# Expert blocks of a macaron layer: weights as the moving operand and a transposed hidden tile, in place of staged stationary weights

## The chip, the cores and the metric

The kernel runs on one core of one Trainium2 chip. The metric is the device time of one launch in microseconds (us). Of the kernel before, three runs gave 1513.58, 1514.3 and 1515.4 us, so its time is the median, 1514.3 us.

## The reference

4096 tokens of width 256 pass through three parts in float32: half a mixture-of-experts layer, an attention part (local in segments of 64, and global over the segment means), and the same half expert layer again.

```python
x = x + 0.5 * ffn(layernorm(x))
x = x + attn(layernorm(x))
x = x + 0.5 * ffn(layernorm(x))      # the same weights as the first

# ffn: 32 experts, each token goes to 6 of them (I = 128), and to a shared expert
combine[t, e] = normalised score of the 6 chosen experts, times 2.5
def expert_step(acc, inp):
    gu, dn, c = inp                  # gu: [2*128, 256], dn: [256, 128]
    g = xf @ gu[:I].T
    u = xf @ gu[I:].T
    o = jax.nn.silu(g) * u @ dn.T
    return (acc + c[:, None] * o, None)
```

## The kernel before, in words

All weights stay in SBUF: `wgu` holds gate and up weights of all 32 experts as [128, 2, 32*256], with the input width split over partitions and two halves `c`; `wdn` holds the down weights as [128, 32*256]. The launch goes through these stages, each written out by hand for every engine: routing (norm, gate, ranks, and token rows scattered into lists by expert in DRAM), a table of blocks, the expert blocks, the sum of the six answers of each token, attention with the second routing between its steps, a second table, the expert blocks again, and the combine with the shared expert.

**The expert blocks** are the stage that the change touches. There are NB = 224 blocks in a launch of the stage, and the stage runs twice (448 blocks). A block is 128 token rows of one expert; which expert is known only at run time, from the table `itab`, which an engine reads into a register. A block carries, beside its 256 token values, a weight and a destination for each of its rows. On its way a block `n` passes:

- SP loads it: `blk[:, n % 4]` from `dispatch_rows` (L485).
- DVE `pick(n)`: two instructions (L1654) pick weight `wcol` and destination `dcol` for the block's expert.
- TensorE `tx(n)`: two transposes of the token rows (L782), and ScalarE copies them to `xbt[:, n % 2]` (L1218).
- ScalarE `stage(n)` copies the expert's 128x512 gate and up weights to a fixed place, `staged[:, n % 2]` (L1226, in the trace `ans<-wgu`, since `staged` lies in the buffer `ans`). The stationary operand of a matmul is then read from that place.
- TensorE, gate and up: four matmuls with `staged` stationary and the 128 tokens of `xbt` moving. The result has the hidden width on the partitions and tokens along the row. It is a float32 matmul, and the trace has two instructions for each, so eight.
- ScalarE `silu` (L1232), then DVE multiplies with the up half and writes `hb` (L1665). `hb` has the hidden width on its partitions, and so serves as the stationary operand of the next matmul as it is.
- TensorE, down: one matmul with `hb` stationary and 256 columns of `wdn` moving, at an address computed from the expert's register (two instructions in the trace).
- DVE computes the row's destination `didx` (L1671), multiplies the result by `wcol` and writes `yb` (L1674), and POOL scatters it to `answers` (L630).

TensorE takes these in a fixed order. Its step `n` is: gate and up of block n, down of block n-2, transposes of block n+2, and the register load of the expert of block n-1 (L808). Steps come four to a turn of a loop, since buffers repeat by two and by four. The helper `mm` records every matmul at L669; the helper `positive` records its waits at L51. The waits on the path are `s.staged` and `s.xt` ahead of gate and up (L790, L791), `s.h` and `s.y` ahead of down, and `s.ld` ahead of the transposes.

DVE's step `n` is: `hb` of block n, `didx` and `yb` of block n-2, `pick` of block n+2. The pick waits until `yb` of block n-2 is written (`s.y`), since that one reads the `wcol` column that the pick writes. ScalarE's step `n` is: silu of block n, stage and copy of block n+2, register load.

Of the kernel before, what the change touches and what calls it, by code (L numbers as in the profile page):

```python
# [10 lines left out]
ALU = mybir.AluOpType  # L11
ACT = mybir.ActivationFunctionType
X_AXIS = mybir.AxisListType.X

P = 128
D = 256
KC = D // P
T = 4096
NT = T // P
E = 32  # L20
I = 128
# [19 lines left out]
NB = 224  # L41
# [5 lines left out]
def positive(eng, sem, value):  # L47

    if isinstance(value, int) and value <= 0:
        return  # L50
    eng.wait_ge(sem, value)  # L51
# [58 lines left out]
def build(nc, x_in, gate_t, gate_bias, wgu_in, wdn_in, wsg_in, wsu_in, wsd_in,  # L110
          wi_l, bi_l, wo_l, bo_l, wi_g, bi_g, wo_g, bo_g, out):
    ctx = ExitStack()
    with ctx:
        def sb(name, shape, dt=F32):
            return ctx.enter_context(nc.sbuf_tensor(name, shape, dt))

        def sem(name):
# [80 lines left out]
        xbt = sb("xbt", [P, 2, D])  # L198
        sg = sb("sg", [P, 2, I])
        hb = sb("hb", [P, 2, I])  # L200
        yb = sb("yb", [P, 4, D])
        picked = sb("picked", [P, 2, E])
        wcol = sb("wcol", [P, 4])
# [26 lines left out]

        diag_twice = flat[:, E * E:E * E + 2 * P].rearrange("p (h b) -> p h b", h=2)
        skip = flat[:, E * E + 2 * P:E * E + 4 * P]
        staged = flat[:, E * E + 4 * P:E * E + 4 * P + 2 * KC * 2 * I].rearrange(
            "p (j c i) -> p j c i", j=2, c=KC)
        at = [0]

        def share(*shape):
# [90 lines left out]
        class ExpertSems:  # L328
            def __init__(self, n):
                self.n = n  # L330
                s = lambda name: sem(f"{name}_{n}")
                self.cnt = s("tb_diag")
                self.bc = s("tb_bc")
                self.tab = s("tb_tab")
                self.ld = [s(f"ex_ld{q}") for q in range(4)]
                self.tx = s("ex_tx")
                self.xt = s("ex_xt")
                self.pick = s("ex_pick")
                self.staged = s("ex_staged")
                self.gu = s("ex_gu")  # L340
                self.sg = s("ex_sg")
                self.h = s("ex_h")
                self.d = s("ex_d")
                self.y = s("ex_y")
                self.take = s("ex_take")
                self.scat = [s(f"ex_scat{q}") for q in range(4)]
# [321 lines left out]
        def mm(out_, lhs, rhs, start=True, stop=True):  # L668
            return nc.tensor.matmul(out_, lhs, rhs, start=start, stop=stop)  # L669
# [97 lines left out]
                m = mm(ps[:, 1, h * P:(h + 1) * P], ones[:], diag_twice[:, h, :])  # L767
            m.then_inc(s.bc, 1)

        TX, GU, DN = 0, 2, 6  # L770

        def pe_experts(pe, s):

            expert = [pe.alloc_register(f"expert{j}_{s.n}") for j in range(2)]
            pe.wait_ge(s.tab, 1)
            pe.wait_ge(ld_exp, 16 * 3 * (NT // 2))

            def tx(n, q):

                pe.wait_ge(s.ld[q], 16 * (n // 4 + 1) if isinstance(n, int) else n * 4 + (16 - 4 * q))  # L780
                for c in range(KC):
                    m = pe.transpose(ps[:, TX + q % 2, c * P:(c + 1) * P], blk[:, q, c * P:(c + 1) * P], ident[:])  # L782
                m.then_inc(s.tx, 1)

            def step(n, q, m=None):
                j = q % 2
                if m is None or n < NB:
                    pe.wait_ge(s.staged, n + 1)  # L790
                    pe.wait_ge(s.xt, n + 1)  # L791

                    for half in range(2):
                        for c in range(KC):
                            g = mm(ps[:, GU + q, half * P:(half + 1) * P],
                                   staged[:, j, c, half * I:(half + 1) * I],
                                   xbt[:, j, c * P:(c + 1) * P], start=(c == 0), stop=(c == KC - 1))
                    g.then_inc(s.gu, 1)
                if m is None or n >= 2:
                    e = pe.snap(expert[j], min_val=0, max_val=E - 1)  # L800
                    pe.wait_ge(s.h, n - 1)
                    positive(pe, s.y, n - 3)
                    mm(ps[:, DN + j, 0:D], hb[:, j, :], wdn[:, bass.ds(e * D, D)]).then_inc(s.d, 1)
                if m is None or n + 2 < NB:
                    tx(n + 2, (q + 2) % 4)

                if m is None or 1 <= n < NB + 1:
                    pe.reg_load(expert[1 - j], itab[0:1, bass.ds(n - 1, 1)])  # L808

            tx(0, 0)  # L810
            tx(1, 1)
            return step
# [401 lines left out]
        def act_experts(act, s):  # L1214
            def xt_copy(n, j):
                act.wait_ge(s.tx, n + 1)
                positive(act, s.gu, n - 1)
                act.copy(xbt[:, j, :], ps[:, TX + j, 0:D]).then_inc(s.xt, 1)  # L1218

            expert = [act.alloc_register(f"staged_expert{j}_{s.n}") for j in range(2)]  # L1220


            def stage(n, j):
                e = act.snap(expert[j], min_val=0, max_val=E - 1)
                positive(act, s.gu, n - 1)
                act.copy(staged[:, j, :, :], wgu[:, :, bass.ds(e * (2 * I), 2 * I)]).then_inc(s.staged, 1)  # L1226

            def step(n, q, m=None):
                j = q % 2
                act.wait_ge(s.gu, n + 1)  # L1230
                positive(act, s.h, n - 1)
                act.activation(sg[:, j, :], ps[:, GU + q, 0:P], ACT.Silu).then_inc(s.sg, 1)  # L1232
                if m is None or n + 2 < NB:
                    stage(n + 2, j)
                    xt_copy(n + 2, j)
                if m is None or n + 3 < NB:
                    act.reg_load(expert[1 - j], itab[0:1, bass.ds(n + 3, 1)])

            act.wait_ge(s.tab, 1)
            act.wait_ge(ld_exp, 16 * 3 * (NT // 2))  # L1240
            for j in range(2):
                act.reg_load(expert[j], itab[0:1, j:j + 1])
            xt_copy(0, 0)
            stage(0, 0)
            xt_copy(1, 1)
            stage(1, 1)
            act.reg_load(expert[0], itab[0:1, 2:3])
            for n in range(4):
                step(n, n, m=0)
            with act.Fori(1, NB // 4 - 1) as g:  # L1250
                for q in range(4):
                    step(g * 4 + q, q)
            for n in range(NB - 4, NB):
                step(n, n % 4, m=0)

        def act_combine(act, s):
            def body(i, j):
# [385 lines left out]
        def v_experts(v, st, s):  # L1643
            start = st.base + st.n
            st.rebase(start)

            def pick(n, q):

                v.wait_ge(s.ld[q], 16 * (n // 4 + 1) if isinstance(n, int) else n * 4 + (16 - 4 * q))

                positive(v, s.pick, n * 2)
                positive(v, s.y, n - 3)
                for k, (col, out_) in enumerate(((COL_W, wcol), (COL_DEST, dcol))):
                    v.scalar_tensor_tensor(  # L1654
                        out=picked[:, k, :], in0=iota_e[:], scalar=etab[:, bass.ds(n, 1)],
                        in1=blk[:, q, col:col + E], op0=ALU.is_equal, op1=ALU.mult,
                        accum_out=out_[:, q:q + 1]).then_inc(s.pick, 1)

            def step(n, q, m=None):
                j = q % 2  # L1660
                if m is None or n < NB:

                    v.wait_ge(s.sg, n + 1)
                    positive(v, s.d, n - 1)
                    v.tensor_tensor(hb[:, j, :], ps[:, GU + q, P:2 * P], sg[:, j, :], ALU.mult).then_inc(s.h, 1)  # L1665
                if m is None or n >= 2:

                    k = (q + 2) % 4
                    positive(v, s.scat[k],
                             16 * ((n - 2) // 4) if isinstance(n, int) else n * 4 - (8 + 4 * k))  # L1670
                    st.did(v.tensor_tensor(didx[:, k:k + 1], dcol[:, k:k + 1], skip[:, bass.ds(n - 2, 1)], ALU.add))  # L1671
                    v.wait_ge(s.d, n - 1)
                    v.wait_ge(s.pick, n * 2 - 2)
                    v.tensor_scalar(yb[:, k, :], ps[:, DN + j, 0:D], wcol[:, k:k + 1], None, ALU.mult).then_inc(s.y, 1)  # L1674
                    st.sync()
                if m is None or n + 2 < NB:
                    pick(n + 2, (q + 2) % 4)

            pick(0, 0)
            pick(1, 1)  # L1680
            for n in range(4):
                step(n, n % 4, m=0)
            one = 1
            with v.Fori(1, NB // 4 - 1) as g:
                for q in range(4):
                    st.rebase(g * (4 * one) + (start + q - 2))
                    step(g * 4 + q, q)
            st.rebase(start + NB - 4 - 2)
            for n in range(NB - 4, NB + 2):
                step(n, n % 4, m=0)  # L1690
# [390 lines left out]
```

## Time and profile before

| what | value |
|---|---|
| three runs, median | 1514.3 us |
| profiled execution, its own time | 1512.02 us |
| span of its instructions | 1510.0 us |
| granted TensorE clock, mean over the span | 0.914 of full |
| expert blocks, first stage | about 275 to 620 us in the span |
| expert blocks, second stage | about 1046 to 1396 us |

The profile is of one execution. Its own time is 2.0 us more than the span between the first and the last instruction, and 2.3 us under the median of the three runs. Engines are named PE (TensorE matmul), PEld (weight load, which overlaps PE), DVE (VectorE), ACT (ScalarE), POOL (GpSimd) and SP. A letter q behind a name is that engine's sequencer: waits, register operations, branches and issues, which are not counted as busy time. Matmul ends are modelled, and matmuls overlap, so the spacing between starts tells more than the duration of one.

### The profile page before, as it was taken

Reading aid. Unit: us, or ns where it says so; the run is one execution under the profiler, and the core shown is the slowest. Engines: PE = TensorE matmul, PEld = TensorE weight load, DVE = VectorE, ACT = ScalarE, POOL = GpSimd, SP = SyncE. Lnnn points to the kernel's source line nnn. Section 1 sums busy time; section 2 is a strip of 40 time slices with the busy share of each in tenths; the row PEclk is TensorE's granted clock in tenths of the full one; section 3 lists DMA queues with packets and bytes.
Section 4 is the critical chain, followed back from the end, with each engine's and each line's share of the span. In section 5 each row is a group of like instructions: output and inputs, shape, how many; then the busy total and the mean of one; then the engine's idle time right before and its main releaser. Section 6 shows DMA issues by size and latency. Waiting matters only on the chain.

```text
span 1510.0 us, 52087 instructions
## 1 busy us (share of the span) xinstructions
PE 1308.6 (87%) x11024; PEld 1155.1 (76%) x11025; DVE 1093.8 (72%) x5500; ACT 747.5 (50%) x2312; POOL 923.4 (61%) x981
## 2 busy tenths in 40 slices
PE   6877771799999999789989989953999999999995
PEld 5766661699999999678767767633999999999885
DVE  6776654588887888567577888873777777777675
ACT  3433330466666666300466666722666666666110
POOL 3777777466666666422026676774666666666686
PEclk9876775799999999899998999955999999999998
DMA  9963333456565555398013333433665655564799
GB/s 305 405 260 130 127 130 127 148 185 186 185 185 184 185 182 183 114 321 274 2 56 123 135 135 132 151 141 121 184 189 181 187 181 185 178 187 138 258 310 310
DMA packets 156144, 275.48 MB, mean 182 GB/s; under 512 B 29094, under 2 KB 108475, under 8 KB 156096
## 3 DMA queue, kind: packets, MB, share of 16 engines
q1 hardware_dynamic: 112000, 157.39, 33.9%
q0 software_dynamic: 39936, 113.33, 20.3%
q10 hardware_dynamic: 4160, 4.19, 0.8%
q8 instruction: 21, 0.34, 0.1%
q14 instruction: 27, 0.22, 0.0%
HBM read 147.90 MB, written 135.27 MB: 188 GB/s over the span
## 4 chain that ended last, share of the span: by engine, by line
PE 30%; DVE 7%; issue 4%; POOL 4%; DMA 3%; ACT 1%; DVEq 1%; POOLq 0%; SPq 0%; ACTq 0%
PE ps L669 26%; PE ps L782 3%; POOL xres L651 2%; DMA ans<-answers 2%; POOL dispatch_rows L614 2%; DVE smax L1882 1%; DVE yb L1799 1%; DVE stats L1421 1%; DVE rstd L1408 0%; DVE newt L1406 0%; DVE newt L1407 0%; DVE mrep L1474 0%; PE ps L677 0%; ACT xnt L1170 0%; DVE prob L1892 0%
## 5 line engine op out<-in xcount | busy, mean ns | idle before, releaser
L630 POOL DMA_INDIRECT answers<-yb,didx x448 | 440.3, 983 | 282.0 <-issue 199.5
L669 PE MATMUL ps<-xbt,ans 128*128 128x128 f32 x3584 | 477.1, 277 | 0.1
L669 PEld LDWEIGHTS ps<-xbt,ans 128*128 128x128 f32 x3584 | 438.7, 193 | 1.2 <-issue 0.7
L1654 DVE SCALAR_TENSOR_TENSOR picked<-iota_e,etab,blk 128x32 f32<-128x32 f32 x896 | 190.4, 250 | 121.9 <-DVE yb L1674 76.6
L1226 ACT COPY ans<-wgu 128x512 f32 x448 | 274.6, 613 | 0.2 <-issue 0.2
L614 POOL DMA_INDIRECT dispatch_rows<-blk,idx x192 | 189.3, 986 | 137.1 <-issue 119.6
L669 PE MATMUL ps<-wdn,hb 128*128 x896 | 267.9, 381 | 1.4 <-DVE yb L1674 1.3
L590 POOL DMA_INDIRECT dispatch_rows<-blk,idx x192 | 187.0, 974 | 78.6 <-issue 57.5
L1232 ACT ACTIVATE sg<-ps 128x128 f32<-128x128 f32 x448 | 124.1, 277 | 219.1 <-PE ps L669 205.3
L1674 DVE TENSOR_SCALAR yb<-ps,wcol 128x256 f32<-128x256 f32 x448 | 216.1, 483 | 0.6 <-PE ps L669 0.5
L782 PE MATMUL ps<-ident,blk 128*128 128x128 f32 x896 | 172.9, 275 | 37.2 <-DMA blk<-dispatch_rows 37.2
L1218 ACT COPY xbt<-ps 128x256 f32<-128x256 f32 x448 | 164.5, 367 | 70.3 <-PE ps L782 70.3
L782 PEld LDWEIGHTS ps<-ident,blk 128*128 128x128 f32 x896 | 126.7, 142 | 82.5 <-issue 36.8
L1665 DVE TENSOR_TENSOR hb<-ps,sg 128x128 f32<-128x128 f32 x448 | 130.1, 290 | 53.0 <-PE ps L669 35.5
L669 PEld LDWEIGHTS ps<-wdn,hb 128*128 128x128 f32 x896 | 136.2, 192 | 3.0 <-issue 3.0
L669 PE MATMUL ps<-wsd,hsh 128*128 128x256 f32 x256 | 91.1, 506 | 5.3 <-DVE hsh L1783 4.9
L1334 ACT ACTIVATE ans<-ps,nmax 128x64 f32<-128x64 f32 x256 | 76.2, 322 | 27.5 <-DVE nmax L1883 27.4
L1671 DVE TENSOR_TENSOR didx<-dcol,ans 128x1 int32<-128x1 f32 x448 | 72.9, 163 | 4.7 <-DMA answers<-yb,didx 2.7
L1654 DVE DVE_READ_ACCUMULATOR picked<-iota_e,etab,blk 128x1 f32 x896 | 74.5, 83 | 0.0
L669 PEld LDWEIGHTS ps<-wsd,hsh 128*128 128x128 f32 x256 | 60.2, 251 | 17.9 <-DVE hsh L1783 4.8
L669 PEld LDWEIGHTS ps<-xnt,wsgu 128*128 128x128 f32 x512 | 68.5, 214 | 2.5
L677 PE MATMUL ps<-ident,yb 128*128 128x128 f32 x128 | 31.3, 335 | 42.8 <-DVE yb L1436 39.4
(216 smaller groups left out, 1905.7 us busy)
## 6 DMA issues: line engine op xcount, KB each, us to landing
blk<-dispatch_rows SPq DMA_DIRECT2D x448, 160.0 KB
ans<-answers SPq DMA_DIRECT2D x54, 512.0 KB, 4.5
ans<-answers SPq DMA_DIRECT2D x54, 256.0 KB, 4.4
wgu<-in_gate_up SPq DMA_DIRECT2D x32, 256.0 KB
answers<-yb,didx POOLq DMA_INDIRECT x448
dispatch_rows<-blk,idx POOLq DMA_INDIRECT x384, 2.5
dispatch_rows<-padt SPq DMA_DIRECT2D x32, 160.0 KB
yb<-answers SPq DMA_DIRECT2D x10, 512.0 KB, 5.1
```

The lines of the kernel that those rows point to most:

```text
L590: pool.indirect_dma_start(out=rows_dram, out_offset=bass.IndirectOffsetOnAxis(ap=idx[:, q, k:k + 1], axis=0), in_=rows[:, q, :], in_offset ...
L614: pool.indirect_dma_start(out=rows_dram, out_offset=bass.IndirectOffsetOnAxis(ap=idx[:, q, k:k + 1], axis=0), in_=rows[:, q, :], in_offset ...
L630: pool.indirect_dma_start(out=answers_dram, out_offset=bass.IndirectOffsetOnAxis(ap=didx[:, q:q + 1], axis=0), in_=yb[:, q, :], in_offset= ...
L669: return nc.tensor.matmul(out_, lhs, rhs, start=start, stop=stop)
L782: m = pe.transpose(ps[:, TX + q % 2, c * P:(c + 1) * P], blk[:, q, c * P:(c + 1) * P], ident[:])
L1218: act.copy(xbt[:, j, :], ps[:, TX + j, 0:D]).then_inc(s.xt, 1)
L1226: act.copy(staged[:, j, :, :], wgu[:, :, bass.ds(e * (2 * I), 2 * I)]).then_inc(s.staged, 1)
L1232: act.activation(sg[:, j, :], ps[:, GU + q, 0:P], ACT.Silu).then_inc(s.sg, 1)
L1334: a = act.activation(ssub[:, at_, :], ps[:, r, c * SEG:(c + 1) * SEG], ACT.Exp, bias=nmax[:, h:h + 1], scale=float(HDL) ** -0.5, accum_out ...
L1654: v.scalar_tensor_tensor(out=picked[:, k, :], in0=iota_e[:], scalar=etab[:, bass.ds(n, 1)], in1=blk[:, q, col:col + E], op0=ALU.is_equal, ...
L1665: v.tensor_tensor(hb[:, j, :], ps[:, GU + q, P:2 * P], sg[:, j, :], ALU.mult).then_inc(s.h, 1)
L1674: v.tensor_scalar(yb[:, k, :], ps[:, DN + j, 0:D], wcol[:, k:k + 1], None, ALU.mult).then_inc(s.y, 1)
```

## The change

Gate and up swap their operands. The tokens in `xbt` become stationary, and the expert's weights are the moving operand, read from `wgu` directly at an address from a register: two matmuls of 256 columns each. The copy `stage` and its buffer go. The result now has tokens on the partitions, so `hb` has them too, and has to be transposed before it can be the stationary operand of the down matmul: TensorE transposes it into PSUM (`HT`) and ScalarE copies it to `hbt`, with semaphores `s.ht` and `s.hts`. The weight of a row is now multiplied in with `hb`, where tokens are on partitions, and `yb` becomes a plain copy. The pick waits for `s.h` in place of `s.y`. TensorE keeps two registers for each parity, for the expert of the current block and of that of the down matmul. The gate and up results use two PSUM banks in place of four.

```diff
@@ pe_experts
-        TX, GU, DN = 0, 2, 6
+        TX, GU, HT, DN = 0, 2, 4, 6
...
             def step(n, q, m=None):
                 j = q % 2
                 if m is None or n < NB:
-                    pe.wait_ge(s.staged, n + 1)
+                    e = pe.snap(now[j], min_val=0, max_val=E - 1)
                     pe.wait_ge(s.xt, n + 1)
-                    for half in range(2):
-                        for c in range(KC):
-                            g = mm(ps[:, GU + q, half * P:(half + 1) * P],
-                                   staged[:, j, c, half * I:(half + 1) * I],
-                                   xbt[:, j, c * P:(c + 1) * P], start=(c == 0), stop=(c == KC - 1))
+                    for c in range(KC):
+                        g = mm(ps[:, GU + j, 0:2 * I], xbt[:, j, c * P:(c + 1) * P],
+                               wgu[:, c, bass.ds(e * (2 * I), 2 * I)], start=(c == 0), stop=(c == KC - 1))
                     g.then_inc(s.gu, 1)
+                if m is None or n + 1 < NB:
+                    pe.reg_mov(old[1 - j], now[1 - j])
+                    pe.reg_load(now[1 - j], itab[0:1, bass.ds(n + 1, 1)])
+                elif n + 1 == NB:
+                    pe.reg_mov(old[1 - j], now[1 - j])
                 if m is None or n >= 2:
-                    e = pe.snap(expert[j], min_val=0, max_val=E - 1)
-                    pe.wait_ge(s.h, n - 1)
+                    e2 = pe.snap(old[j], min_val=0, max_val=E - 1)
+                    pe.wait_ge(s.hts, n - 1)
                     positive(pe, s.y, n - 3)
-                    mm(ps[:, DN + j, 0:D], hb[:, j, :], wdn[:, bass.ds(e * D, D)]).then_inc(s.d, 1)
+                    mm(ps[:, DN + j, 0:D], hbt[:, j, :], wdn[:, bass.ds(e2 * D, D)]).then_inc(s.d, 1)
+                if m is None or 1 <= n < NB + 1:
+                    pe.wait_ge(s.h, n)
+                    pe.transpose(ps[:, HT + 1 - j, 0:P], hb[:, 1 - j, :], ident[:]).then_inc(s.ht, 1)
                 if m is None or n + 2 < NB:
                     tx(n + 2, (q + 2) % 4)
-                if m is None or 1 <= n < NB + 1:
-                    pe.reg_load(expert[1 - j], itab[0:1, bass.ds(n - 1, 1)])
@@ act_experts
-            def step(n, q, m=None):
-                j = q % 2
-                act.wait_ge(s.gu, n + 1)
-                positive(act, s.h, n - 1)
-                act.activation(sg[:, j, :], ps[:, GU + q, 0:P], ACT.Silu).then_inc(s.sg, 1)
+            def step(n, j, m=None):
+                if m is None or n < NB:
+                    act.wait_ge(s.gu, n + 1)
+                    positive(act, s.h, n - 1)
+                    act.activation(sg[:, j, :], ps[:, GU + j, 0:I], ACT.Silu).then_inc(s.sg, 1)
+                if m is None or n >= 1:
+                    act.wait_ge(s.ht, n)
+                    positive(act, s.d, n - 2)
+                    act.copy(hbt[:, 1 - j, :], ps[:, HT + 1 - j, 0:P]).then_inc(s.hts, 1)
                 if m is None or n + 2 < NB:
-                    stage(n + 2, j)
                     xt_copy(n + 2, j)
-                if m is None or n + 3 < NB:
-                    act.reg_load(expert[1 - j], itab[0:1, bass.ds(n + 3, 1)])
@@ v_experts
-                positive(v, s.y, n - 3)
+                positive(v, s.h, n - 3)
...
-                    positive(v, s.d, n - 1)
-                    v.tensor_tensor(hb[:, j, :], ps[:, GU + q, P:2 * P], sg[:, j, :], ALU.mult).then_inc(s.h, 1)
+                    positive(v, s.ht, n - 1)
+                    v.wait_ge(s.pick, n * 2 + 2)
+                    v.scalar_tensor_tensor(out=hb[:, j, :], in0=ps[:, GU + j, I:2 * I],
+                                           scalar=wcol[:, q:q + 1], in1=sg[:, j, :],
+                                           op0=ALU.mult, op1=ALU.mult).then_inc(s.h, 1)
...
-                    v.wait_ge(s.pick, n * 2 - 2)
-                    v.tensor_scalar(yb[:, k, :], ps[:, DN + j, 0:D], wcol[:, k:k + 1], None, ALU.mult).then_inc(s.y, 1)
+                    v.tensor_copy(yb[:, k, :], ps[:, DN + j, 0:D]).then_inc(s.y, 1)
```

## Rows read from the trace of the kernel before

**Rows 1.** Busy time by stretch; the third and fifth are the expert stages.

```profile
core 0: us, PE busy (x) PEld busy (x) DVE busy (x) ACT busy (x) POOL busy (x), PEclk, DMA share, GB/s
275.40:620.00 344.60, 344.47 (x2658) 321.99 (x2658) 276.85 (x1539) 235.16 (x665) 213.94 (x218) 0.99 0.58 178
...
1046.00:1396.00 350.00, 348.86 (x2686) 325.25 (x2686) 273.58 (x1565) 238.94 (x673) 216.63 (x221) 0.99 0.58 177
```

**Rows 2.** Groups by line and form in 310 to 450 us: busy, mean, idle before.

```profile
L669 PE MATMUL ps<-xbt,ans 128*128 128x128 f32 x724 | 95.9, 275 | 0.0
L630 POOL DMA_INDIRECT answers<-yb,didx x91 | 89.4, 983 | 51.4 <-issue 51.1 <-DVE yb L1674 0.3
...
L1226 ACT COPY ans<-wgu 128x512 f32 x91 | 55.8, 613 | 0.0
L669 PE MATMUL ps<-wdn,hb 128*128 x182 | 54.4, 381 | 0.0
...
L782 PE MATMUL ps<-ident,blk 128*128 128x128 f32 x182 | 34.8, 273 | 0.0
L1218 ACT COPY xbt<-ps 128x256 f32<-128x256 f32 x91 | 33.4, 367 | 0.0
...
L1232 ACT ACTIVATE sg<-ps 128x128 f32<-128x128 f32 x91 | 25.2, 277 | 44.2 <-PE ps L669 43.7 <-issue 0.5
```

**Rows 3.** Timeline of PE, 500 to 506 us: start, length, what, how many.

```profile
500.05 1.06 PE L669 MATMUL ps<-xbt,ans 128*128 128x128 f32 x8
500.94 0.60 PE L669 MATMUL ps<-wdn,hb 128*128 x2
501.38 0.38 PE L782 MATMUL ps<-ident,blk 128*128 128x128 f32 x2
501.60 1.06 PE L669 MATMUL ps<-xbt,ans 128*128 128x128 f32 x8
...
504.69 1.06 PE L669 MATMUL ps<-xbt,ans 128*128 128x128 f32 x8
```

**Rows 4.** Timeline in the combine: four float32 instructions of 256 columns in a row.

```profile
1400.41 1.03 PE L669 MATMUL ps<-wsd,hsh 128*128 128x256 f32 x4
1401.28 0.94 PE L669 MATMUL ps<-blk,wsgu 128*128 128x128 f32 x7
```

**Rows 5.** Timeline of DVE and ACT in one block period, 500 to 504 us.

```profile
501.81 0.29 DVE L1665 TENSOR_TENSOR hb<-ps,sg 128x128 f32<-128x128 f32 x1 [0.24 <-PE ps L669]
...
502.04 0.16 DVE L1671 TENSOR_TENSOR didx<-dcol,ans 128x1 int32<-128x1 f32 x1
502.18 0.48 DVE L1674 TENSOR_SCALAR yb<-ps,wcol 128x256 f32<-128x256 f32 x1
...
502.87 0.25 DVE L1654 SCALAR_TENSOR_TENSOR picked<-iota_e,etab,blk 128x32 f32<-128x32 f32 x1 [0.20 <-DVE yb L1674]
...
503.21 0.29 DVE L1665 TENSOR_TENSOR hb<-ps,sg 128x128 f32<-128x128 f32 x1
```

**Rows 6.** DVE from PSUM at 128x256: two tensors, with and without a scalar.

```profile
L1554 DVE SCALAR_TENSOR_TENSOR xres<-ps,xres x32: 404/414/425, 35.3 to 242.0; 128x256 f32 x24, 128x256 f32<-128x256 f32 x8
...
L1730 DVE TENSOR_TENSOR xres<-ps,xres x32: 384/392/425, 639.9 to 718.2; 128x256 f32<-128x256 f32 x32
```

**Rows 7.** TensorE's sequencer, 403.9 to 406.6 us: count, ns, first and last start.

```profile
L791 PEldq EVENT_SEMAPHORE  x2: 51/51/51, 403.9 to 405.6; - x2
...
L800 PEldq MOVE  x1: 37/37/37, 404.1 to 404.1; - x1
...
L51 PEldq EVENT_SEMAPHORE  x1: 51/51/51, 404.3 to 404.3; - x1
...
L669 PEldq FUSED_REGOPS  x2: 46/49/52, 404.4 to 405.9; - x2
...
L808 PEldq TENSOR_LOAD <-itab x2: 298/300/303, 404.7 to 406.3; - x2
...
L818 PEldq ALU_OP  x1: 32/32/32, 405.1 to 405.1; - x1
L818 PEldq COMPARE_BRANCH  x1: 208/208/208, 405.2 to 405.2; - x1
```

**Rows 8.** Timeline of ACT, 403.5 to 406 us.

```profile
403.54 0.37 ACT L1218 COPY xbt<-ps 128x256 f32<-128x256 f32 x1
```

**Rows 9.** Timeline at the second stage's start, 1047 us.

```profile
1047.15 0.62 ACT L1226 COPY ans<-wgu 128x512 f32 x1
...
1047.82 1.78 PEld L669 LDWEIGHTS ps<-xbt,ans 128*128 128x128 f32 x8 [0.22 <-ACT ans L1226]
```

**Rows 10.** Register loads of TensorE from `itab` over the launch: shortest, median, longest.

```profile
L808 PEldq TENSOR_LOAD <-itab x448: 296/304/637, 277.1 to 1395.0; - x150
```

More of the change, by code:

```diff
@@ L200, in build @@
         hb = sb("hb", [P, 2, I])
+        hbt = sb("hbt", [P, 2, I])
         yb = sb("yb", [P, 4, D])
@@ L232, in build @@
         skip = flat[:, E * E + 2 * P:E * E + 4 * P]
-        staged = flat[:, E * E + 4 * P:E * E + 4 * P + 2 * KC * 2 * I].rearrange(
-            "p (j c i) -> p j c i", j=2, c=KC)
         at = [0]
@@ L338, in __init__ @@
                 self.pick = s("ex_pick")
-                self.staged = s("ex_staged")
                 self.gu = s("ex_gu")
@@ L342, in __init__ @@
                 self.h = s("ex_h")
+                self.ht = s("ex_ht")
+                self.hts = s("ex_hts")
                 self.d = s("ex_d")
@@ L768, in pe_table @@
             m.then_inc(s.bc, 1)
-        TX, GU, DN = 0, 2, 6
+        TX, GU, HT, DN = 0, 2, 4, 6
         def pe_experts(pe, s):
-            expert = [pe.alloc_register(f"expert{j}_{s.n}") for j in range(2)]
+            now = [pe.alloc_register(f"expert_now{j}_{s.n}") for j in range(2)]
+            old = [pe.alloc_register(f"expert_old{j}_{s.n}") for j in range(2)]
             pe.wait_ge(s.tab, 1)
             pe.wait_ge(ld_exp, 16 * 3 * (NT // 2))
+            pe.reg_load(now[0], itab[0:1, 0:1])
+            pe.reg_mov(now[1], 0)
+            pe.reg_mov(old[0], 0)
+            pe.reg_mov(old[1], 0)
             def tx(n, q):
@@ L1218, in xt_copy @@
                 act.copy(xbt[:, j, :], ps[:, TX + j, 0:D]).then_inc(s.xt, 1)
[L1220 to L1226, printed above, removed]
-            def step(n, q, m=None):
-                j = q % 2
-                act.wait_ge(s.gu, n + 1)
-                positive(act, s.h, n - 1)
-                act.activation(sg[:, j, :], ps[:, GU + q, 0:P], ACT.Silu).then_inc(s.sg, 1)
+            def step(n, j, m=None):
[7 more added lines that the diff above has]
+                    act.copy(hbt[:, 1 - j, :], ps[:, HT + 1 - j, 0:P]).then_inc(s.hts, 1)
                 if m is None or n + 2 < NB:
-                    stage(n + 2, j)
                     xt_copy(n + 2, j)
-                if m is None or n + 3 < NB:
-                    act.reg_load(expert[1 - j], itab[0:1, bass.ds(n + 3, 1)])
[L1239 to L1242, printed above, removed]
             xt_copy(0, 0)
-            stage(0, 0)
             xt_copy(1, 1)
[L1246 to L1254, printed above, removed]
+            step(0, 0, m=0)
+            step(1, 1, m=0)
+            step(2, 0, m=0)
+            step(3, 1, m=0)
+            with act.Fori(2, NB // 2 - 1) as pair:
+                step(pair * 2, 0)
+                step(pair * 2 + 1, 1)
+            for n in range(NB - 2, NB + 1):
+                step(n, n % 2, m=0)
         def act_combine(act, s):
```

## The prediction, as it was put on record

> **What bounds the kernel now.** I read the busy time by stretch first, then the groups by line in the steady part of a stage, then the timeline of PE for some block periods, and last the sequencer of TensorE. The change touches only the two expert stages, so what counts is the time of one block there, times 448.
>
> In both stages PE is busy for all but a microsecond of some 345, at a granted clock of 0.99 of full; DVE is busy for 80%, ACT for 68%, the DMA engines for 58% [rows 1]. A busy share alone can deceive for PE, since its instructions overlap. The groups by line settle it: none of the three PE groups has any idle time before it, while the silu waited 43.7 us for PE [rows 2]. So TensorE goes through its step with no gap, and others wait for it. The timeline gives the step by its starts: gate and up to down 0.89 us, down to transposes 0.44, transposes to the next gate and up 0.22, and three periods, from 500.05 to 504.69, take 4.64 us, that is 1.547 each [rows 3]. I use 1.545, which the three parts give with the middle one at 0.435; the rows are rounded to 0.01. The reader should see that the mean of a matmul, 275 ns [rows 2], is not its price: eight in 0.89 us are 0.111 each, the down pair of 256 columns 0.2175 each, the transposes 0.11 each.
>
> DVE is the second in line. From one `hb` to the next are 1.40 us in a row with hardly a hole, of which 0.20 is the pick waiting for `yb` [rows 5]. ACT needs 0.277 + 0.613 + 0.367 = 1.26 us [rows 2], POOL 0.98 and some issue time [rows 2]. All are under 1.545.
>
> **The change, part by part.** *Gate and up on PE.* Eight instructions of 128 columns become four of 256: the same columns, half the instructions. The combine has exactly such a run, four float32 instructions of 256 columns, and the next group starts 0.87 us after it [rows 4]. So 0.89 becomes 0.87, a gain of 0.02. That the moving operand lies at a computed address I cost at nothing on the array, since the down pair has such an address too and keeps 0.2175 [rows 3].
>
> *The new transpose.* One transpose of 128x128 is one instruction. Two of the same kind take 0.22 from start to next start [rows 3], so it adds 0.11 us. It cannot hide: no group of PE has idle time before it [rows 2]. The lower bound is nothing and the upper one its whole duration of 0.273 [rows 2], if it could not overlap its neighbours. I take 0.11, as its two siblings in the same loop stand between the same kinds of matmul. The Trainium skill, page "TensorE: Matmul & The Clock Gate", section on PE-mode transpose, gives about 275 ns for a 128x128 transpose within a kernel. The trace has this number as the duration and not as the spacing, so by the spacing the page's figure would be no cost on the path; if it were, it is the third rival below.
>
> Sum of the step: 0.87 + 0.435 + 0.11 + 0.22 = 1.635 us, 0.09 above 1.545. Times 448 blocks: +40.3 us. Rounding in the rows allows 0.01 either way, or 4.5 us.
>
> *What leaves ACT.* The staging copy, 0.613 us, goes; a 128x128 copy out of PSUM comes, which I put at the silu's 0.277 (below 0.367, the copy twice as wide [rows 2]). ACT's period falls to 0.92 us. Not on the path, so worth nothing in the steady part; its copy of the first block did hold the first gate and up: that started after the stage copy, some 0.6 us late [rows 9]. Twice 0.6 comes back there. At each stage's end the last block passes one more transpose and copy, 0.27 + 0.28, so twice 0.55 is lost. The two cancel.
>
> *DVE.* `hb` takes a scalar more: at 128x256 the form with a scalar has 414 ns against 392 [rows 6], so about 0.30 for 0.29; taking 0.07 more would change nothing. `yb` as a plain copy lies between 0.39 and 0.48, the two-tensor form and the present one [rows 5, 6]. The wait of 0.20 ahead of the pick goes, since `hb` of two blocks back is long written. DVE then needs about 1.2 us of a 1.635 period. Its new waits in front of `hb` (transposed two blocks back; picked two steps ahead) are met early. Behind `hb` stand `didx`, `yb` and the picks, and POOL waits for `yb`; with 0.4 us in hand none of it gets late.
>
> *The longer round through TensorE.* Count from the start of gate and up of block n, at 0. They end issuing at 0.87; silu (0.28), `hb` (0.30) and the hand-overs are done by about 1.7. The transpose of block n stands behind gate and up and down of the next step, at 1.635 + 1.305 = 2.94, so it waits for nothing, with 1.2 us in hand. It is complete 0.273 later, at 3.21; ACT's copy takes it to about 3.53; the down matmul wants it at 2 x 1.635 + 0.87 = 4.14: 0.6 in hand. The token copy behind it on ACT has 1 us. PSUM banks repeat by two now, but the bank of block n was read by `hb` of n before its transpose, which PE issues ahead of block n+2. So no array wait appears by data.
>
> *TensorE's sequencer.* This is where it gets tight. Before, it stands at the `xt` wait (403.9, right when the copy that began at 403.54 for 0.37 ends [rows 8]), and passes 1.6 us later through the same wait, with the loop's branch in between; in the next step it is done with its load at 406.3 + 0.3, 1.0 us after 405.6 [rows 7]. A register operation takes 0.10 us from start to start, the load of a register 0.3 and then 0.1, the end of a turn (an operation, a branch of 0.208 and another) 0.45 [rows 7]. The changed step has one more move for the current expert, two address operations for the two matmuls, one move to `old`, and at most one value for the new wait, and one wait less: +0.3 to +0.4. So 1.35 us in a plain step and 1.85 in one with the branch, 5.9 in four against 4 x 1.635 = 6.54. It keeps up on the mean. But it can't run ahead freely: it stops at the `hts` wait of step n until about 0.30 after gate and up n start (3.53 + 0.04 less two periods). From there: 0.2 to the down matmul, 0.25 to the transposes, 0.45 for the branch, 0.3 to the next gate and up: 1.50, where the weights for them want loading at 1.635 - 0.11 = 1.52. In the step with the branch it is at the edge; in the others 0.45 is in hand. I bound the stall by 0 and 0.15 us in a turn of four, near the lower end, and take 0.02: 112 turns give +2 us.
>
> Altogether +42 us. Against the profiled execution's 1512.0 that is 1554.3; the median of the runs stands 2.3 above it, so 1556.6, say 1557. DMA moves the same bytes in a longer time, POOL issues the same scatters; neither changes.
>
> **The rivals.**
>
> *The sequencer becomes the bound.* If an address costs two operations in place of one, if the load of the register takes up to 0.637 in place of 0.3, its longest [rows 10], or if the branch leg is longer, a step costs up to +0.55 us. Before, four steps need about 3 x 1.1 + 1.6 = 4.9, so they would need 7.1, or 1.78 a block: +0.235 x 448 = +105, 1620 us. From halfway, 1.70 a block, +70: 1584 us. For it speaks how near the count comes; against it that most steps have 0.4 in hand and that dispatching 16 matrix instructions between L791 and the move costs hardly anything (0.2 in all [rows 7]).
>
> *The changed step is not longer.* Faster would need the new transpose below the 0.02 that gate and up give back, that is under 20 ns from start to start against 110 in rows 3; at nothing it is -0.02 x 448 = -9 us, 1505. The one mechanism for it is that the transpose would fill a hole at the turn from 256-column matmuls to transposes. No idle time in front of any PE group speaks for such a hole. At 20 ns it would be no change, 1514.
>
> *The transpose does not overlap.* Then it costs 0.273: the step is 1.80, +0.253 x 448 = +113, so 1628. Only the duration speaks for it, and the spacing of its siblings against it.
>
> **How the numbers follow.** PE's own stream with at most 0.15 of stall a turn: 0.70, own range 1549 to 1577 (below: 0.01 a block less, no stalls, and 1 us for the ends of the stages; above: 0.01 a block and 17 us of stalls in place of 2). The sequencer as bound: 0.21, 1577 to 1625. No overlap: 0.03. Not longer: 0.06, half faster and half the same. A measurement of this kernel tells about 0.2% from no change. The range 1547 to 1600 leaves out the 0.06 below and about 0.10 above. Chances: faster 0.03, same 0.03, slower 0.94.
>
> **What would show it.** Right: the starts of successive gate-and-up groups 1.63 apart, that group 0.87, the new transpose 0.11, no idle before PE groups but some before the first one after a branch; ACT at about 55% busy in the stage, DVE with holes before `hb` that PE releases, and the pick no longer waiting for `yb`. Wrong by the sequencer: idle time of PE by issue, or the sequencer's operations end to end with no gap through all four steps. Wrong by data: PE waiting for ACT's `hbt` copy. Any lowered granted clock in the stage would add to each of these.

## The result and the profile after

| | before | after |
|---|---|---|
| median of the runs | 1514.3 us (9 runs, 1504.03 to 1517.93) | 1549.06 us (9 runs, 1543.71 to 1552.96) |
| ratio | | 1.0231, interval 1.0205 to 1.0257 |
| profiled execution, its own time | 1512.02 us | 1549.17 us |
| span | 1510.0 us | 1547.4 us |

The change makes the kernel slower by 34.8 us by the medians and 37.2 us by the profiled executions. Forecast were 1557 us, and a range of 1547 to 1600.

The busy time by stretch after the change, with the windows moved to where the stages now lie, answers to [rows 1]:

```profile
core 0: us, PE busy (x) PEld busy (x) DVE busy (x) ACT busy (x) POOL busy (x), PEclk, DMA share, GB/s
...
275.40:640.00 364.60, 364.60 (x2009) 317.70 (x2007) 262.47 (x1554) 188.09 (x669) 216.29 (x220) 0.99 0.56 169
...
1066.00:1430.00 364.00, 362.49 (x1999) 316.06 (x2000) 266.88 (x1554) 188.65 (x668) 214.67 (x219) 0.99 0.56 170
```

TensorE is still busy without a gap at the same granted clock, 0.99. ACT fell from 68% to 52%, DVE from 80% to 72%. The engines that the change relieved were not the ones that set the time.

The timeline of PE after the change, three block periods, answers to [rows 3]:

```profile
490.86 1.03 PE L669 MATMUL ps<-wgu,xbt 128*128 x4
491.73 0.59 PE L669 MATMUL ps<-wdn,hbt 128*128 x2
492.16 0.27 PE L816 MATMUL ps<-ident,hb 128*128 128x128 f32 x1
492.27 0.38 PE L787 MATMUL ps<-ident,blk 128*128 128x128 f32 x2
492.49 1.03 PE L669 MATMUL ps<-wgu,xbt 128*128 x4
...
495.74 1.03 PE L669 MATMUL ps<-wgu,xbt 128*128 x4
```

From start to start: gate and up 0.87 us, down 0.43, the new transpose 0.11, the two old ones 0.22. Three periods take 495.74 - 490.86 = 4.88, so one takes 1.627 us against 1.547 before, 0.080 more. The new transpose is shown as 0.27 long, but the next one starts 0.11 after it.

The stage's length is best read from the first and the last down matmul, which the view by tile gives. Before, first stage and second:

```profile
L669 PE MATMUL ps<-wdn,hb x448: 378/380/479, 280.5 to 624.9; 128*128 x150
...
L669 PE MATMUL ps<-wdn,hb x448: 378/380/478, 1052.5 to 1396.6; 128*128 x150
```

After:

```profile
L669 PE MATMUL ps<-wdn,hbt x448: 379/379/478, 280.4 to 642.1; 128*128 x150
...
L669 PE MATMUL ps<-wdn,hbt x448: 379/379/478, 1073.0 to 1434.7; 128*128 x150
```

344.4 and 344.1 us became 361.7 and 361.7: +17.3 and +17.6, together +34.9. That is the whole difference of the medians. Between the stages lie 427.6 us before and 430.9 after; in the profiled runs of the experiments this stretch takes 426.5 to 437.5 us with the same code in it, so a difference of 3.3 us between two profiled runs says nothing of the change. The stage lengths repeat far better: the changed kernel profiled a second time, in the run with the unused load below, has 361.7 and 361.8 us. For that reason I compare stage lengths below, and give the ratio beside them.

Each ratio below is to executions of the kernel before that ran beside that experiment. Their median was 1517.93 us for the swap alone, the doubled transpose, the staging copy and the unused load, 1513.79 us for the transpose alone, the pick, the used load and the single extra copy, and 1513.55 us for the two extra copies. So medians of different experiments are not subtracted from each other.

The groups by line and form after the change, 310 to 450 us, answer to [rows 2]:

```profile
L669 PE MATMUL ps<-wgu,xbt 128*128 x344 | 88.5, 380 | 0.0
...
L669 PE MATMUL ps<-wdn,hbt 128*128 x174 | 51.8, 379 | 0.0
...
L1675 DVE COPY yb<-ps 128x256 f32<-128x256 f32 x86 | 36.0, 418 | 0.0
L787 PE MATMUL ps<-ident,blk 128*128 128x128 f32 x173 | 33.1, 273 | 0.0
...
L1665 DVE SCALAR_TENSOR_TENSOR hb<-ps,wcol,sg 128x128 f32<-128x128 f32 x86 | 30.1, 350 | 32.0 <-ACT sg L1235 19.6 <-PE ps L816 12.3
...
L816 PE MATMUL ps<-ident,hb 128*128 128x128 f32 x87 | 23.7, 273 | 0.0
L1239 ACT COPY hbt<-ps 128x128 f32<-128x128 f32 x86 | 22.9, 266 | 22.4 <-PE ps L816 22.4
```

Before, the line of `hb` in the same window was:

```profile
L1665 DVE TENSOR_TENSOR hb<-ps,sg 128x128 f32<-128x128 f32 x91 | 26.5, 291 | 6.6 <-PE ps L669 5.1 <-ACT sg L1232 0.2
```

All four PE groups have no idle time before them after the change; DVE is idle for 32.0 us before `hb`, where it was for 6.6. `hb` takes 350 ns in place of 290, `yb` 418 in place of 484, the new copy on ACT 266.

### The profile page after: what moved, and what is told of

It reads as the page before. It is cut to its first block and busy times, and to the rows that moved or that the text cites. A ratio compares the mean times of both kernels' runs of the same rounds, so it can differ in the third digit from the quotient of the medians.

```text
span 1547.4 us, 49304 instructions
## 1 busy us (share of the span) xinstructions
PE 1346.2 (87%) x9680; PEld 1144.1 (74%) x9681; DVE 1069.1 (69%) x5500; ACT 650.3 (42%) x2311; POOL 924.9 (60%) x981
## 5 line engine op out<-in xcount | busy, mean ns | idle before, releaser
L669 PE MATMUL ps<-wgu,xbt 128*128 x1792 | 463.6, 381 | 0.0
L669 PEld LDWEIGHTS ps<-wgu,xbt 128*128 128x128 f32 x1792 | 307.3, 192 | 23.6
L1665 DVE SCALAR_TENSOR_TENSOR hb<-ps,wcol,sg 128x128 f32<-128x128 f32 x448 | 157.1, 351 | 167.4 <-ACT sg L1235 99.0
L669 PE MATMUL ps<-wdn,hbt 128*128 x896 | 267.0, 380 | 1.8 <-ACT hbt L1239 1.8
L1653 DVE SCALAR_TENSOR_TENSOR picked<-iota_e,etab,blk 128x32 f32<-128x32 f32 x896 | 190.3, 250 | 62.0 <-DMA blk<-dispatch_rows 32.4
L787 PE MATMUL ps<-ident,blk 128*128 128x128 f32 x896 | 172.8, 275 | 34.8 <-DMA blk<-dispatch_rows 34.8
L669 PEld LDWEIGHTS ps<-wdn,hbt 128*128 128x128 f32 x896 | 168.9, 190 | 27.2 <-issue 3.6
L1675 DVE COPY yb<-ps 128x256 f32<-128x256 f32 x448 | 186.9, 417 | 2.3 <-PE ps L669 2.3
L1239 ACT COPY hbt<-ps 128x128 f32<-128x128 f32 x448 | 119.2, 266 | 117.8 <-PE ps L816 117.6
L787 PEld LDWEIGHTS ps<-ident,blk 128*128 128x128 f32 x896 | 112.4, 142 | 69.8 <-DMA blk<-dispatch_rows 36.2
L816 PE MATMUL ps<-ident,hb 128*128 128x128 f32 x448 | 122.1, 273 | 0.0
L816 PEld LDWEIGHTS ps<-ident,hb 128*128 128x128 f32 x448 | 63.3, 141 | 11.8
```

The costliest lines, as they stand in the source:

```text
L816: pe.transpose(ps[:, HT + 1 - j, 0:P], hb[:, 1 - j, :], ident[:]).then_inc(s.ht, 1)
L1239: act.copy(hbt[:, 1 - j, :], ps[:, HT + 1 - j, 0:P]).then_inc(s.hts, 1)
L1653: v.scalar_tensor_tensor(out=picked[:, k, :], in0=iota_e[:], scalar=etab[:, bass.ds(n, 1)], in1=blk[:, q, col:col + E], op0=ALU.is_equal, ...
L1665: v.scalar_tensor_tensor(out=hb[:, j, :], in0=ps[:, GU + j, I:2 * I], scalar=wcol[:, q:q + 1], in1=sg[:, j, :], op0=ALU.mult, op1=ALU.mult ...
L1675: v.tensor_copy(yb[:, k, :], ps[:, DN + j, 0:D]).then_inc(s.y, 1)
```

## The experiments

**The swap alone.** The transpose of `hb` and its copy are taken out, and `hb` is used as it is. TensorE waits for `hb` one place earlier, ahead of gate and up, and DVE's `hb` waits for the down matmul (`s.d`) in place of the transpose.

```diff
-                    pe.wait_ge(s.hts, n - 1)
...
-                    mm(ps[:, DN + j, 0:D], hbt[:, j, :], wdn[:, bass.ds(e2 * D, D)]).then_inc(s.d, 1)
-                if m is None or 1 <= n < NB + 1:
-                    pe.wait_ge(s.h, n)
-                    pe.transpose(ps[:, HT + 1 - j, 0:P], hb[:, 1 - j, :], ident[:]).then_inc(s.ht, 1)
+                    mm(ps[:, DN + j, 0:D], hb[:, j, :], wdn[:, bass.ds(e2 * D, D)]).then_inc(s.d, 1)
...
-                    act.copy(hbt[:, 1 - j, :], ps[:, HT + 1 - j, 0:P]).then_inc(s.hts, 1)
```

> The changed kernel without the transpose of the hidden tile and its copy: hb is used as it is for the down matmul, so the routed experts' output is wrong; everything else is as changed. TensorE's stream as the bound (my theory): the step is 0.865 + 0.432 + 0.219 = 1.516 us by the start-to-start spacings after the change, 0.029 under the kernel before, so -13 us against before, about 1501. If the lengthening of the step came from elsewhere (TensorE's sequencer with its extra address operations, or VectorE's longer hb), the step would stay near 1.626 and the time near 1549.

Measured: 1499.24 us, ratio 0.988 (0.986 to 0.9899) to the kernel before. The first stage, by the view by tile:

```profile
L669 PE MATMUL ps<-wdn,hb x448: 379/379/478, 278.5 to 615.8; 128*128 x150
```

337.3 us, 7.1 less than before; the second takes 337.2 against 344.1, so 14.0 less together, against 13 expected. The timeline of PE shows it within a block:

```profile
500.84 1.03 PE L669 MATMUL ps<-wgu,xbt 128*128 x4
501.70 0.59 PE L669 MATMUL ps<-wdn,hb 128*128 x2
502.14 0.38 PE L787 MATMUL ps<-ident,blk 128*128 128x128 f32 x2
502.36 1.03 PE L669 MATMUL ps<-wgu,xbt 128*128 x4
```

A period is 1.52 us, and gate and up take 0.86 where they took 0.89 [rows 3]. Swapping the operands is a gain in itself, and the sequencer's added address operations and the longer `hb` cost nothing here. The ratio stands for some 18 us (15 to 21), 4 more than the stages show. Where those 4 us are is not shown; the routed experts' output is wrong in this run, and it feeds the second routing.

**The transpose alone**, in the kernel before: the first transpose of the token rows is issued twice.

```diff
-                for c in range(KC):
+                for c in (0, 0, 1):
                     m = pe.transpose(ps[:, TX + q % 2, c * P:(c + 1) * P], blk[:, q, c * P:(c + 1) * P], ident[:])
```

> The kernel before with the first transpose of the token rows issued twice, into the same place: one more transpose a block and nothing else of the change. Stream as the bound: the step goes from 1.545 to 1.655 us, +49 us over the kernel before, ratio about 1.032, which with the swap's -0.029 gives the change's +0.081. If the added transpose were hidden before (rival), 1514.

Measured: 1560.99 us, ratio 1.0297 (1.0244 to 1.0349). The timeline of PE:

```profile
500.80 0.60 PE L669 MATMUL ps<-wdn,hb 128*128 x2
501.24 0.49 PE L782 MATMUL ps<-ident,blk 128*128 128x128 f32 x3
501.56 1.06 PE L669 MATMUL ps<-xbt,ans 128*128 128x128 f32 x8
```

Three transposes take 501.56 - 501.24 = 0.32 us where two took 0.22. The stages take 367.5 and 367.4 us, +46.4 together, against +49 expected.

**The transpose doubled**, in the changed kernel.

```diff
+                    pe.transpose(ps[:, HT + 1 - j, 0:P], hb[:, 1 - j, :], ident[:])
                     pe.transpose(ps[:, HT + 1 - j, 0:P], hb[:, 1 - j, :], ident[:]).then_inc(s.ht, 1)
```

> The changed kernel with the transpose of the hidden tile issued twice into the same place. Stream as the bound: one more instruction of 0.1095 us a block, 448 of them, +49 us over the changed kernel, about 1598, and a step of 1.735 us. If there were slack in the stream after the transpose, less than that; if a transpose did not overlap (0.273), +122 us.

Measured: 1597.94 us, ratio 1.0518 (1.0486 to 1.055) to the kernel before. The timeline of PE:

```profile
501.81 0.27 PE L816 MATMUL ps<-ident,hb 128*128 128x128 f32 x1
501.92 0.27 PE L817 MATMUL ps<-ident,hb 128*128 128x128 f32 x1
502.03 0.38 PE L787 MATMUL ps<-ident,blk 128*128 128x128 f32 x2
```

The second transpose starts 0.11 us after the first. The stages take 386.0 and 385.9 us, +48.5 over the changed kernel, against +49 expected. One transpose costs 0.104 to 0.108 us in every block, whether in the one kernel or the other. By stage lengths the three runs add up: -14.0 for the swap and +46.4 to +48.5 for a transpose make +32.4 to +34.5, and the change has +34.9.

**The staging copy**, in the kernel before, cut to 2 columns from 512.

```diff
-                act.copy(staged[:, j, :, :], wgu[:, :, bass.ds(e * (2 * I), 2 * I)]).then_inc(s.staged, 1)
+                wide = 2 * I if isinstance(n, int) and n < 2 else 1
+                act.copy(staged[:, j, :, 0:wide], wgu[:, :, bass.ds(e * (2 * I), wide)]).then_inc(s.staged, 1)
```

> The kernel before, with the staging copy cut to one column of gate-and-up weights for each half in all but the first two blocks (128x2 in place of 128x512), so the routed experts' output is wrong. It takes some 0.4 us a block from ScalarE and nothing from TensorE. Theory: the removed copy was off the path and worth nothing, 1514 within 0.2%. Rival: the copy, or its traffic in SBUF beside TensorE's reads, cost the kernel before something; then it is faster by up to 0.4 x 448 = 179 us.

Measured: 1517.76 us, ratio 0.9999 (0.998 to 1.0017). The group of the copy, 310 to 450 us:

```profile
L1227 ACT COPY ans<-wgu 128x2 f32 x91 | 17.2, 189 | 0.0
```

It takes 189 ns in place of 613 [rows 2], and the time stands still: the stages take 344.4 and 344.0 us, against 344.4 and 344.1. So the 0.42 us that the copy lost, and the weights that it no longer moved, were worth nothing. The copy is still issued and waited for in this run; that its last 0.19 us were worth nothing too is argued from the idle time that none of the PE groups had before them [rows 2].

**The pick waits for `yb` again**, in the changed kernel.

```diff
-                positive(v, s.h, n - 3)
+                positive(v, s.y, n - 3)
```

> The changed kernel with one part undone: VectorE's pick waits for yb again. 0.2 us a block come back into VectorE's queue, which has 0.3 to 0.4 in hand. Theory: nothing changes, 1549, the step stays at 1.626 us, and hb waits less. If VectorE were close to the bound, up to +0.2 x 448 = +90 us.

Measured: 1549.96 us, ratio 1.0224 (1.0166 to 1.0282), the changed kernel's time; the stages take 361.9 and 362.0 us, 0.5 over it together. The groups by line in 310 to 450 us:

```profile
L1653 DVE SCALAR_TENSOR_TENSOR picked<-iota_e,etab,blk 128x32 f32<-128x32 f32 x172 | 36.4, 249 | 17.1 <-DVE yb L1675 16.9 <-issue 0.2
...
L1665 DVE SCALAR_TENSOR_TENSOR hb<-ps,wcol,sg 128x128 f32<-128x128 f32 x86 | 30.1, 351 | 20.9 <-PE ps L816 9.3 <-ACT sg L1235 8.6
```

The pick's wait of 0.2 us a block is back, and `hb` idles 20.9 us in place of 32.0. Idle time moved from one place of DVE's queue to another.

**An unused register load** on TensorE's queue, in the changed kernel.

```diff
+            spare = pe.alloc_register(f"spare_{s.n}")
...
+                if True:
+                    pe.reg_load(spare, itab[0:1, 0:1])
                 if m is None or n + 1 < NB:
```

> The changed kernel with one more register load from itab on TensorE's queue in every step, its value unused. No array work is added. I count the sequencer at 5.8 us busy in a turn of four blocks that takes 6.5; four more loads of about 0.4 make 7.4, 1.85 a block, so the sequencer becomes the bound: +0.22 x 448 = +100 us over the changed kernel, about 1650, with idle time of TensorE put down to issue. If the sequencer had much more room than I count, nothing changes and it stays at 1549.

Measured: 1547.67 us, ratio 1.0205 (1.0178 to 1.0233). But the view by tile, for `itab`, has one load of TensorE's a block as without the edit:

```profile
L807 PEldq TENSOR_LOAD <-itab x446: 297/308/721, 273.7 to 1430.0; - x149
```

The load whose value nothing used is not in the executed program. So this run tells nothing of the sequencer; it is a second measurement of the changed kernel.

**A register load that is used.** The expert of the down matmul is loaded again, not moved.

```diff
+                if m is not None and n == 0:
+                    pe.reg_mov(old[1 - j], now[1 - j])
+                elif m is None or n + 1 < NB:
+                    pe.reg_load(old[1 - j], itab[0:1, bass.ds(n - 1, 1)])
                 if m is None or n + 1 < NB:
-                    pe.reg_mov(old[1 - j], now[1 - j])
                     pe.reg_load(now[1 - j], itab[0:1, bass.ds(n + 1, 1)])
```

> The changed kernel with the expert of the down matmul read from itab by a second register load in each step, in place of the move from the other register (the same value). No array work is added. From the trace after the change I count TensorE's sequencer idle for about 0.7 us in a turn of four blocks that takes 6.50. A load and its address take 0.4 us in place of the move's 0.1, so 1.2 more a turn: the sequencer needs 7.0, or 1.75 a block, and becomes the bound: +0.125 x 448 = +56 us over the changed kernel, about 1605, with idle time of TensorE by issue. If only the array's stream counted, 1549.

Measured: 1614.3 us, ratio 1.0654 (1.0606 to 1.0702). Both loads are in the trace now:

```profile
L807 PEldq TENSOR_LOAD <-itab x446: 294/297/617, 273.4 to 1492.0; - x149
L805 PEldq TENSOR_LOAD <-itab x444: 297/303/515, 274.5 to 1491.6; - x148
```

And the list of waits, 310 to 600 us, has TensorE waiting for nothing but its own issue:

```profile
PEld ps L669 <- issue: 38.4, 96, 0.7
...
PE ps L669 <- issue: 10.1, 42, 0.3
```

The idle time stands before the weights of the down matmul, as in this row of the timeline of weight loads:

```profile
503.96 0.30 PEld L669 LDWEIGHTS ps<-wdn,hbt 128*128 128x128 f32 x2 [0.64 <-issue]
```

The stages take 396.1 and 395.5 us, +68.2 over the changed kernel, with not one instruction more on the array. That is 0.153 us a block, more than the 0.125 expected, and a turn of four blocks takes 396.1 / 223 x 4 = 7.10 us, where the changed kernel takes 361.7 / 223 x 4 = 6.49. The sequencer is the bound there. The page "Advanced Engine Details and Errata" of the Trainium skill, section Sequencer Loop, says that engine instructions can be read and queued while a control instruction executes. The changed kernel agrees: its branch of 208 ns and its loads leave no gap in PE. This run shows where that ends, namely when the register work of a turn is longer than the array's.

**The hidden tile later by a copy.** In the changed kernel ACT first copies the transposed tile to an unused place.

```diff
+        twin = flat[:, E * E + 4 * P:E * E + 4 * P + 2 * I].rearrange("p (j i) -> p j i", j=2)
...
+                    act.copy(twin[:, 1 - j, :], ps[:, HT + 1 - j, 0:P])
                     act.copy(hbt[:, 1 - j, :], ps[:, HT + 1 - j, 0:P]).then_inc(s.hts, 1)
```

> The changed kernel with the transposed hidden tile first copied to an unused place and then to hbt, so that the down matmul's operand is ready 0.27 us later. By the data alone there are 0.6 us in hand and nothing changes, 1549. By the sequencer, which stops at the wait for hbt and has the rest of its step behind it, some 0.26 us are in hand before weights are wanted, less in the step with the branch; then a stall of up to 0.2 us a turn appears, up to +22 us, with TensorE idle before the down matmul or the gate and up behind it.

Measured: 1547.28 us, ratio 1.0198 (1.0147 to 1.0249); the stages take 362.1 and 362.2 us, 0.9 over the changed kernel together. Nothing changed beyond that. Back-to-back copies of ACT overlap, so `hbt` came only some 0.17 us later and not 0.27, too little to tell the two counts apart.

**Later by two copies**: the same with a second copy to another unused place.

```diff
+        twin = flat[:, E * E + 4 * P:E * E + 4 * P + 4 * I].rearrange("p (j i) -> p j i", j=4)
...
+                    for k in range(2):
+                        act.copy(twin[:, 2 * k + 1 - j, :], ps[:, HT + 1 - j, 0:P])
                     act.copy(hbt[:, 1 - j, :], ps[:, HT + 1 - j, 0:P]).then_inc(s.hts, 1)
```

> The changed kernel with the transposed hidden tile copied twice to unused places before it is copied to hbt. One extra copy had delayed hbt by 0.17 us only, as copies of ScalarE overlap, and nothing changed; two delay it by 0.33. By the data alone the down matmul's weights are wanted some 0.40 us after hbt and its hand-over, so nothing would change: 1549. By the sequencer, which is done with the dispatch of the down matmul 0.26 us before its weights are loaded, and in the step with the branch with that of gate and up 0.26 us before, 0.07 us of stall appears in two or three of four steps: +16 to +24 us over the changed kernel, about 1569, with TensorE's weight load idle by issue.

Measured: 1579.81 us, ratio 1.0435 (1.0396 to 1.0474). The timeline shows the copies and the down matmul's weight load behind them:

```profile
500.81 0.43 ACT L1241 COPY ans<-ps 128x128 f32<-128x128 f32 x2 [0.39 <-PE ps L817]
501.13 0.28 ACT L1242 COPY hbt<-ps 128x128 f32<-128x128 f32 x1
...
501.55 0.34 PEld L670 LDWEIGHTS ps<-wdn,hbt 128*128 128x128 f32 x2
```

And the list of waits, 310 to 600 us, with the groups of weight loads in the same window, shows what became of them:

```profile
PEld ps L670 <- issue: 27.1, 129, 0.4
```

```profile
L670 PEld LDWEIGHTS ps<-wgu,xbt 128*128 128x128 f32 x689 | 117.4, 190 | 8.8
...
L670 PEld LDWEIGHTS ps<-wdn,hbt 128*128 128x128 f32 x344 | 53.0, 188 | 31.1 <-issue 27.1
```

`hbt` starts 0.32 us after the first copy. TensorE's weight load is idle 129 times in about 172 blocks, by issue, and the stages take 375.1 and 374.8 us, +26.5 over the changed kernel. So the cover ends between 0.17 and 0.33 us. The data alone had 0.40 in hand by the expectation's count; the sequencer's dispatch behind the wait had 0.26, and it is the one that fits. The copy into `hbt` ends at 501.41 and its tile is loaded as weights at 501.55. In these 0.14 us lie the hand-over of the semaphore and one of the sequencer's address operations (at 501.5), and the view of waits puts the idle time down to issue. The cost was a little above the 16 to 24 us expected, and all of it stands before the down matmul; the expectation had put a part of it before gate and up in the step with the branch.

## Why the prediction was right, and where it missed

**What bounds the kernel**: right. TensorE's stream was full before and is full after. The staging copy, 0.4 us shorter, changed nothing (0.9999), while one more transpose cost 46.4 us in the kernel before and 48.5 in the changed one.

**Gate and up, and the transpose**: the mechanism was right, the size a little off. The prediction gave the swap -0.02 us a block and the transpose +0.11, together +0.09 and +40.3 us. Measured were -14.0 us for the swap, 0.031 a block, and 0.104 to 0.108 a block for the transpose. The change itself has 0.080 a block by three periods, and +34.9 us by the stages, 0.078 a block. The mis-sized term is the swap's: 0.89 and 0.87 were read from starts rounded to 0.01, and the difference between 0.02 and 0.03 can't be read from them. The prediction allowed 4.5 us for rounding. Over the two stages the step came out 5.4 us under the +40.3, about 5 of them by the swap.

**The transpose's duration is not its price**: the rival with 0.273 a block is out. Three siblings in a row take 0.32 us, and the doubled transpose cost 0.108 a block. The Trainium skill, page "TensorE: Matmul & The Clock Gate", section on PE-mode transpose, has about 275 ns for a 128x128 transpose in a kernel, measured in bf16. The float32 transposes of this trace agree with it by their duration, 273 ns, and cost 0.104 to 0.108 us in a full stream.

**The ends of the stages** were set at zero, as two terms that cancel: 0.6 us back at the start, where the first gate and up had waited for the staging copy, and 0.55 lost at the end. The first of them failed. At the second stage's start, before and after:

```profile
1046.88 0.37 ACT L1218 COPY xbt<-ps 128x256 f32<-128x256 f32 x1 [34.94 <-PE ps L782]
...
1047.32 0.69 PE L782 MATMUL ps<-ident,blk 128*128 128x128 f32 x2 [0.47 <-DMA blk<-dispatch_rows]
...
1047.83 2.07 PE L669 MATMUL ps<-xbt,ans 128*128 128x128 f32 x8
```

```profile
1067.69 0.37 ACT L1229 COPY xbt<-ps 128x256 f32<-128x256 f32 x1 [33.54 <-PE ps L787]
...
1068.20 0.69 PE L787 MATMUL ps<-ident,blk 128*128 128x128 f32 x2 [0.55 <-DMA blk<-dispatch_rows]
...
1068.68 1.06 PE L669 MATMUL ps<-wgu,xbt 128*128 x2
```

From the first token copy to the first gate and up are 0.95 us before and 0.99 after. TensorE's order puts the transposes of the second block ahead of that matmul, and they wait for the second block's DMA in both kernels. So the staging copy was one of two things that ended there almost together, and taking it away gave nothing back. At the second stage's end the combine's first matmul starts 2.38 us after the last one of gate and up before the change (1394.47 to 1396.84) and 3.14 after it (1431.78 to 1434.92), so 0.76 is lost where 0.55 was counted. At a few tenths of a microsecond twice a launch, the total is too coarse to show either.

**What leaves ACT and DVE**: right that it is worth nothing. `hb` was mis-sized, 0.350 us and not 0.30: the row of 414 against 392 ns was for a wider tile, with a scalar of another form. With the idle time that DVE has before `hb`, it cost nothing. The holes before `hb` came, but of their 32.0 us the silu on ACT ended 19.6 and PE 12.3, where the prediction named PE alone. That ACT would be at 55% came out as 52%.

**The sequencer**: the count was somewhat high, and the stall taken from it did not come. The prediction had it busy for 5.9 of 6.54 us in a turn, with the step of the branch at the edge, and took +2 us. No PE group has idle time. The run with the used load gives a turn of 7.10 us; the new load with its address takes about 0.5 in place of a move's 0.1 (an estimate from rows 7's spacings of register operations and the loads' 0.3), so 1.6 of a turn are added and the changed kernel's own register work is about 5.5 us. Some 1.0 us in four blocks is what divides this kernel from that rival.

**The longer round**: here the prediction counted wrong. It gave `hbt` 0.6 us in hand, up to the start of the down matmul. It did follow the sequencer from its wait for `hbt`, but to the next gate and up, where it saw the edge. The place that gives way first is nearer: the weights of the down matmul are loaded ahead of it, and only after the sequencer's operations behind the wait. The runs with later copies bound the true cover at 0.17 to 0.33 us, and put the stall there. It did not show in the result since the change stays within it. The true margin was about half of the one counted, or less, and that it sufficed was luck.

**Where it was in the range**: 1549.06 lies 7.5 us under the forecast of 1556.6, and at the lower edge of the 1549 to 1577 that the prediction gave to this mechanism. Of these, 5.4 us are the step, most of it the swap, and 2 the stall that did not come.

No version here with the right output beats the kernel before: the swap leaves the hidden tile with tokens on the partitions, so its gain of 14 us comes with a transpose that costs about 47.

## What to carry to other kernels

When an engine's stream has no gap, price a change by what it adds to and takes from that stream, from start to start and not by durations, and read the spacing over many periods before calling a difference of 0.03 us known. Work that other engines lose is worth nothing then, even a copy of 0.6 us a block. And where a queue stops at a wait, count the slack from there through what the queue still has to do, such as address operations, up to the first thing that is wanted, here the weight load and not the matmul.

## What the runs showed of the hardware that was not expected

- TensorE's sequencer can be the bound with the array partly idle: one register load more a block, 0.30 us each, cost 68 us in 448 blocks, shown as idle by issue.
- ACT copies of 128x128 out of PSUM that follow each other start about 0.16 us apart, though each is 0.27 long: two copies and a third began within 0.32 us.
- Behind a wait for another engine's copy, TensorE loaded the copied tile as weights 0.14 us after the copy's end in the run with two extra copies (501.41 to 501.55), and not at once.
- A register load whose value nothing uses was not in the executed program (446 loads at L807 in place of twice as many).
